# Count matrix of a graph network: eight PSUM banks in turn, bank waits every four parts, one-hots of four parts in one instruction

## The chip, the core and the metric

The kernel runs on one core of a Trainium2 chip. Its engines run their own instruction streams and meet at semaphores: TensorE (PE) multiplies into PSUM, VectorE (DVE) and ScalarE (ACT) do elementwise work, GpSimd (POOL) and SyncE (SP) issue transfers. Each engine has a sequencer, which works off register operations, register loads, waits and branches itself and hands the other instructions to the engine. PSUM has eight banks of 512 fp32 columns. The metric is the time of one execution of the whole program on the device, in microseconds (us).

## The reference

Four graph layers run over the same graph of 6250 nodes and 200,000 edges. What matters here is what they share, the sums over the edges into each node:

```python
edge_index = jnp.stack([src, dst])
h = jnp.maximum(_layernorm(x, axis=-1), 0.0)
x = x + _L0_gnn_ref(h, edge_index, L0_gnn_W, L0_gnn_b)
...
x = x + _L3_gnn_ref(h, edge_index, L3_gnn_W_in, ..., L3_gnn_b_out)

# layer 0:  jax.ops.segment_sum(x[src] @ W + b, dst, num_segments=num_nodes) / degree
# layer 3, three times:  segment_sum(norm * hw[row], col, num_segments=N)
```

In layers 0 and 3 the weight of an edge does not depend on an attribute of the edge. So the kernel makes one matrix that holds, for each pair of nodes, how many edges lead from the one to the other, and both layers multiply with it. The destinations are drawn as 6250 times the square of a uniform number, so low node numbers have far more edges than high ones.

## The kernel before

The program runs in blocks, one after the other: the edges are sorted by source block and destination window (the block "keys"), the count matrix is made (the block "adjacency"), and the layers follow. The change is in the block "adjacency" and in a few steps that prepare its tables in "keys".

**Parts, windows, panels.** The source nodes form NB = 49 blocks of 128. The destination nodes form NW = 25 windows of WD = 256. The sorted edges are cut into T2 = 2792 parts: a part is at most 128 edges with one source block and one destination window. Two windows make a panel of 512 columns, which fills one PSUM bank; a source block has NK = 13 panels, so there are PANELS = 637 of them. The parts are worked off in Q2 = 349 batches of GK = 8.

**DVE** makes the one-hots of a batch (function `hots`): for each part `src_hot` (128 edges by 128 source nodes) and `dst_hot` (128 edges by 256 columns), each a comparison of the constant row `iota_h` with one number of each edge, taken from `lanes`. There is room for HB = 4 batches. It waits for the semaphore `block_mm`, which counts matmuls, until the batch three before is used up, and raises `ends_hot` after each four parts.

**PE** multiplies the two one-hots of each part (function `count`); the product adds the part's counts to 256 columns of a bank. Where these columns are is not known when the program is built: they lie in the table `part_to`, in SBUF. So PE's sequencer loads, for each batch, one number that says how many banks must have been emptied before the last part of the batch may be added (`panels_out`, checked against its bounds), waits for the semaphore `emptied` to reach it, and then loads the eight column numbers of the batch in one register load.

**ACT** empties the banks (function `take`): for each panel its sequencer loads the number of the panel's last part from `panel_end`, waits until `block_mm` has reached it, copies the bank to SBUF as fp16 (`panels`) and then writes zeros over the bank of the panel before, which raises `emptied`. SP sends each copied panel to memory.

Seven banks are used. Within a source block the panel k takes bank k, or k - 7 from the eighth panel on, so ACT's addresses are constants of the program; the number that PE waits for is the panel's running number plus 2.

`turns` unrolls four batches into one pass of a loop; `wait_past` (line 154) is a wait whose number depends on the loop register.

Of the kernel before, what the change touches and what calls it, by code (L numbers as in the profile page):

```python
# [82 lines left out]
HB = 4  # L83
NK = -(-NW // 2)
PANELS = NB * NK
PANEL_BANK = tuple(k if k < 7 else k - 7 for k in range(NK))
BANKS = 7
# [69 lines left out]
def graph_kernel(nc, x_in, src_in, dst_in, e17, e32, w):  # L157
    out_h = w["out"]
    top = ExitStack()
    with top:  # L160
# [499 lines left out]
        ADJ_MADE = 6  # L660
        adj_ctx = ExitStack()
        with adj_ctx:
# [5 lines left out]
            panel_end = accT[64:65, 0:PANELS].bitcast(I32)  # L668
            lanes = tmp("lanes", [P, 2, TP], BF16)
            iota_h = tmp("iota_h", [P, WD], BF16)  # L670

            with ExitStack() as ctx:
# [39 lines left out]
                panel_f = stmp("panel_f", [NB, 2, NW])  # L712
# [8 lines left out]
                def _(g):  # L721
                    g.iota(lane_no[:, :], [[0, 1]], base=0, channel_multiplier=1).then_inc(made.sem, 1)
                    g.iota(iota_h[:, :], [[1, WD]], base=0, channel_multiplier=0,
                           allow_small_or_imprecise_dtypes=True).then_inc(made.sem, 1)
                    g.memset(ones2[:, :], 1.0).then_inc(made.sem, 1)
# [3 lines left out]
                    g.wait_ge(made.sem, m0 + 5)  # L729
# [67 lines left out]
                def place_buckets(v):  # L797
# [28 lines left out]
                    step(v, v.memset(info[:, NW, 2:3], float((PANELS + 2) << 12)))  # L826
# [8 lines left out]
                def place_panels(v):  # L835


                    of_window, panel = panel_i[:, 0, :], panel_i[:, 1, :]
                    link(v, v.tensor_copy(of_window, iota[0:NB, 0:NW]))
                    link(v, v.tensor_scalar(panel, of_window, 1, None, ALU.logical_shift_right))  # L840
                    step(v, v.tensor_scalar(of_window, of_window, 1, 8, ALU.bitwise_and, ALU.logical_shift_left))
                    link(v, v.tensor_copy(panel_f[:, 1, :], panel))
                    step(v, v.tensor_copy(panel_f[:, 0, :], of_window))
                    link(v, v.tensor_scalar(row_no[:, 1:2], row_no[:, 0:1], float(NK), 2.0, ALU.mult, ALU.add))
                    link(v, v.tensor_scalar(til[:, :], panel_f[:, 1, :], row_no[:, 1:2], None, ALU.add))
                    link(v, v.scalar_tensor_tensor(out=panel_f[:, 0, :], in0=panel_f[:, 1, :], scalar=512.0,
                                                   in1=panel_f[:, 0, :], op0=ALU.mult, op1=ALU.add))
                    link(v, v.tensor_scalar(panel_f[:, 1, :], panel_f[:, 1, :], float(BANKS), -512.0 * BANKS,
                                            ALU.is_ge, ALU.mult))
                    link(v, v.tensor_tensor(panel_f[:, 0, :], panel_f[:, 0, :], panel_f[:, 1, :], ALU.add))  # L850
                    link(v, v.scalar_tensor_tensor(out=info[:, 0:NW, 2], in0=til[:, :], scalar=4096.0,
                                                   in1=panel_f[:, 0, :], op0=ALU.mult, op1=ALU.add))
# [196 lines left out]
            with ExitStack() as ctx:  # L1049
                def btmp(name, shape, dt=F32):  # L1050
                    return sbuf(name, shape, dt, ctx)
                src_hot = btmp("src_hot", [P, HB, GK, P], BF16)
                dst_hot = btmp("dst_hot", [P, HB, GK, WD], BF16)
# [12 lines left out]
                def _(v):  # L1066
                    v.memset(no_lanes[:, :], 0.0).then_inc(nothing.sem, 1)

                    def hots(q, turn, r):
                        past(v, block_mm, (q - (HB - 1)) * GK)  # L1070
                        v.sem_inc(passed_v.sem, 1)
                        for j in range(GK):
                            v.tensor_scalar(src_hot[:, r, j, :], iota_h[:, 0:P], lanes[:, 0, dyn(q * GK + j, 1)], None,  # L1073
                                            ALU.is_equal)
                            last = v.tensor_scalar(dst_hot[:, r, j, :], iota_h[:, :], lanes[:, 1, dyn(q * GK + j, 1)], None,  # L1075
                                                   ALU.is_equal)
                            if j % 4 == 3:
                                last.then_inc(ends_hot.sem, 1)
# [1056 lines left out]
```

## Time and profile before

| | |
|---|---|
| time, median of 3 runs | 9552.27 us (9532.85 to 9563.3) |
| profiled execution, its own time | 9577.67 us |
| its span, first to last instruction | 9575.8 us |
| mean granted TensorE clock, share of 2.4 GHz | 0.692 |
| before the block "adjacency" | 884.0 us |
| the block "adjacency" (884 to 1958 us) | 1074.0 us |
| after it, the layers | 7617.8 us |
| busy in the block: DVE, PE, ACT | 1034.3, 662.9, 653.4 us |

The profiled execution is one more run, some 25 us above the median. Busy time leaves out what the sequencers do themselves (register loads, register operations, waits, branches); the profile lists these under an engine's name with a q behind it.

### The profile page before, as it was taken

What the parts mean: (1) busy time and instruction counts of PE and PEld (TensorE: products, weight loads), DVE (VectorE), ACT (ScalarE), POOL (GpSimd) and SP (SyncE); (2) the same over time, 40 slices, a digit from 0 to 9 for tenths busy, and PEclk for the clock granted to TensorE, in tenths of its full rate; (3) what the DMA queues carried; (4) which work ended last, traced back from release to release, by engine and by line L of the source; (5) the groups of instructions that cost most, each with busy time, mean ns of one, the idle gap of its engine ahead of it and who ended that gap; (6) DMA issues with size and microseconds to landing.
All of it is one profiled execution on the core that took longest, in us unless ns stands there. A gap on an engine that the chain in (4) does not pass through costs nothing. (4 is left out here: it accounts for less than half of the span.)

```text
span 9575.8 us, 148104 instructions
## 1 busy us (share of the span) xinstructions
PE 6173.7 (64%) x29799; PEld 4268.2 (45%) x29800; DVE 4848.0 (51%) x20045; ACT 1775.1 (19%) x3492; POOL 3221.2 (34%) x3353
## 2 busy tenths in 40 slices
PE   1512666678544455455445458878888878879999
PEld 0511333356333333333333335555555555568777
DVE  6887999942455555555555543333333333332222
ACT  0002666610111111111111111111111111100000
POOL 0003000000455445545544425555555555500000
PEclk9955555579676766766766666665565566569999
DMA  1051222245322222222222312222222222326666
GB/s 35 1 182 40 75 75 75 75 172 194 75 62 61 60 61 61 61 60 62 61 60 61 56 26 35 34 35 35 35 35 33 34 34 35 33 90 264 238 241 236
DMA packets 1052830, 765.90 MB, mean 80 GB/s; under 512 B 869013, under 2 KB 978277, under 8 KB 1033206
## 3 DMA queue, kind: packets, MB, share of 16 engines
q1 hardware_dynamic: 897158, 511.13, 18.6%
q0 software_dynamic: 131808, 243.11, 10.8%
q10 hardware_dynamic: 23776, 10.58, 0.4%
q8 instruction: 43, 0.70, 0.0%
q14 instruction: 45, 0.37, 0.0%
HBM read 659.36 MB, written 143.22 MB: 84 GB/s over the span
## 5 line engine op out<-in xcount | busy, mean ns | idle before, releaser
L1745 POOL DMA_INDIRECT rows<-node_rows_wide,idx_ring x1612 | 1536.0, 953 | 1531.9 <-DMA idx_ring<-sorted_pairs 1063.6
L1745 POOL DMA_INDIRECT rows<-node_rows,idx_ring x1612 | 1525.6, 946 | 1212.3 <-DMA idx_ring<-src_all 727.7
L1794 PE MATMUL ps_sum<-hots,act_ring 128*97 128x128 f32 x3224 | 701.6, 386 | 1527.4 <-DVE accT L1788 873.4
L1794 PEld LDWEIGHTS ps_sum<-hots,act_ring 128*97 128x97 f32 x3224 | 579.0, 243 | 1872.5 <-DVE accT L1788 1565.2
L1782 DVE TENSOR_SCALAR hots<-iota,lane_all 128x128 f32<-128x128 f32 x1612 | 461.8, 287 | 1823.8 <-remote 1255.8
L1794 PE MATMUL ps_sum<-hots,msg 128*96 128x128 f32 x3224 | 722.9, 399 | 420.8 <-DVE hots L1782 224.9
L1321 PE MATMUL ps_conv<-conv_rows,adj_ring 128*128 128x288 bf16 x7497 | 942.1, 288 | 48.5 <-DMA adj_ring<-adjacency 25.9
L1821 PE MATMUL ps_e<-w1e,aT 128*128 128x384 f32 x1612 | 916.3, 711 | 24.5 <-DVE aT L1856 24.5
L1099 PE MATMUL ps_blocks<-dst_hot,src_hot 128*128 128x256 bf16 x2792 | 659.9, 416 | 410.8 <-ACT ps_blocks L1120 288.2
L1788 DVE TENSOR_TENSOR accT<-accT,ps_sum 97x128 f32 (+1 forms) x3224 | 907.8, 282 | 11.4 <-DVE accT L1788 4.9
L1321 PEld LDWEIGHTS ps_conv<-conv_rows,adj_ring 128*128 128x128 f16 x7497 | 738.3, 99 | 237.2 <-issue 26.7
L1794 PEld LDWEIGHTS ps_sum<-hots,msg 128*96 128x96 f32 x3224 | 625.2, 258 | 450.7 <-DVE accT L1788 361.2
L1901 PEld LDWEIGHTS ps_w<-w2w,hid 97*128 97x128 f32 x3224 | 586.2, 273 | 524.1 <-issue 478.9
L1075 DVE TENSOR_SCALAR dst_hot<-iota_h,lanes 128x256 bf16<-128x256 bf16 x2792 | 792.6, 284 | 0.0
L1073 DVE TENSOR_SCALAR src_hot<-iota_h,lanes 128x128 bf16<-128x128 bf16 x2792 | 705.6, 253 | 30.9 <-PE ps_blocks L1099 22.6
L1856 DVE STREAM_TRANSPOSE aT<-attr_ring 128x128 f32<-128x128 f32 x403 | 125.6, 312 | 1174.9 <-DMA attr_ring<-sorted_attr 1133.2
L1894 PE MATMUL ps_e<-aT,w 18*96 18x512 f32 x806 | 660.1, 911 | 46.9 <-ACT aT L1810 32.4
L1901 PE MATMUL ps_w<-w2w,hid 97*128 97x96 f32 x3224 | 670.6, 374 | 27.5 <-issue 16.3
L1099 PEld LDWEIGHTS ps_blocks<-dst_hot,src_hot 128*128 128x128 bf16 x2792 | 372.2, 133 | 698.7 <-issue 582.4
L1810 ACT ACTIVATE aT<-ps_t 18x512 f32<-18x512 f32 x403 | 235.6, 585 | 1989.5 <-remote 1453.3
L1779 DVE TENSOR_SCALAR hots<-iota,lane_all,gate 128x128 f32<-128x128 f32 x1612 | 569.7, 356 | 14.6
L1821 PEld LDWEIGHTS ps_e<-w1e,aT 128*128 128x128 f32 x1612 | 429.5, 294 | 237.4 <-issue 203.1
(323 smaller groups left out, 6544.8 us busy)
## 6 DMA issues: line engine op xcount, KB each, us to landing
adj_ring<-adjacency SPq DMA_DIRECT2D x144, 2176.0 KB, 7.8
adjacency<-panels SPq DMA_DIRECT2D x588, 128.0 KB, 1.7
idx_ring<-sorted_pairs SPq DMA_DIRECT2D x1612, 1.0 KB
attr_ring<-sorted_attr SPq DMA_DIRECT2D x1612, 16.0 KB
rows<-node_rows_wide,idx_ring POOLq DMA_INDIRECT x1612
attr_ring<-sorted_attr SPq DMA_DIRECT2D x1612, 8.5 KB
rows<-node_rows,idx_ring POOLq DMA_INDIRECT x1612
sorted_attr<-in_edge_attr SPq DMA_DIRECT2D x5, 5000.0 KB
```

The lines of the kernel that those rows point to most:

```text
L1073: v.tensor_scalar(src_hot[:, r, j, :], iota_h[:, 0:P], lanes[:, 0, dyn(q * GK + j, 1)], None, ALU.is_equal)
L1075: last = v.tensor_scalar(dst_hot[:, r, j, :], iota_h[:, :], lanes[:, 1, dyn(q * GK + j, 1)], None, ALU.is_equal)
L1099: pe.matmul(ps_b[:, dyn(at[j], WD)], src_hot[:, r, j, :], dst_hot[:, r, j, :], start=False, stop=True, skip_group_check=True).then_inc(blo ...
L1321: last = pe.matmul(ps[:, d, 0:width], ring[:, c, s * cols + d * P:s * cols + (d + 1) * P], nodes[:, c * CB + s, 0:width], start=(c == 0 an ...
L1745: g.indirect_dma_start(out=rows[:, r, j, 0:width], out_offset=None, in_=table, in_offset=bass.IndirectOffsetOnAxis(ap=idx, axis=0)).then_i ...
L1779: last = v.tensor_scalar(hots[:, r % 2, j, :], iota[:, :], lane, gate[:, r % 3, j:j + 1], ALU.is_equal, ALU.mult)
L1782: last = v.tensor_scalar(hots[:, r % 2, j, :], iota[:, :], lane, None, ALU.is_equal)
L1788: v.tensor_tensor(acc, acc, ps_sum[0:M, ra % 2, j, :], ALU.add).then_inc(added.sem, 1)
L1794: last = pe.matmul(ps_sum[0:M, r % 2, j, :], what(r, j), hots[:, r % 2, j, :], start=True, stop=True)
L1821: last = pe.matmul(ps_e[:, r % 2, c, 0:4 * D], aT[:, r % 2, :], w1e[:, 2 * c:2 * c + 2, :].rearrange("p j d -> p (j d)"), start=True, stop ...
L1894: pe.matmul(ps_e[0:D, r % 2, :], w17[:, :], aT[:, r % 2, :], start=True, stop=True).then_inc(edge_mm.sem, 1)
L1901: last = pe.matmul(ps_w[:, r % 2, j, 0:D], hid[:, r % 2, j * P:(j + 1) * P], w2w[:, :], start=True, stop=True)
```

## The change

It does four things in the block "adjacency".

1. DVE's one-hots of four parts are made by one instruction for each of the two tiles. The four parts lie innermost (`[..., 128, HK]`), `iota_h` repeats each column number four times, and the edges' numbers are read as a row of four that is used again for each column. The form changes from a comparison of a tensor with one number for each partition to a comparison of two tensors.
2. PE reads its operands from these tiles at a step of four elements.
3. PE's number for the wait is loaded for each four parts instead of each eight, and after the load of the eight column numbers instead of ahead of it.
4. All eight banks are used, in turn over the running number of the panel; the number that PE waits for is the running number plus 1. ACT's addresses now depend on the running number: its sequencer loads two column numbers for each panel from a new table, `panel_col`.

```diff
 HB = 4
+HK = 4
-PANEL_BANK = tuple(k if k < 7 else k - 7 for k in range(NK))
-BANKS = 7
+BANKS = 8
...
+            panel_col = accT[96:97, 0:(PANELS // BANKS + 1) * BANKS].bitcast(I32)
-            iota_h = tmp("iota_h", [P, WD], BF16)
+            iota_h = tmp("iota_h", [P, WD, HK], BF16)
...
-                    g.iota(iota_h[:, :], [[1, WD]], base=0, channel_multiplier=0,
+                    g.iota(iota_h[:, :, :], [[1, WD], [0, HK]], base=0, channel_multiplier=0,
                            allow_small_or_imprecise_dtypes=True).then_inc(made.sem, 1)
+                    g.wait_ge(made.sem, m0 + 2)
+                    g.iota(panel_col, [[0, PANELS // BANKS + 1], [2 * WD, BANKS]], base=0, channel_multiplier=0)\
+                        .then_inc(made.sem, 1)
...
-                src_hot = btmp("src_hot", [P, HB, GK, P], BF16)
-                dst_hot = btmp("dst_hot", [P, HB, GK, WD], BF16)
+                src_hot = btmp("src_hot", [P, HB, GK // HK, P, HK], BF16)
+                dst_hot = btmp("dst_hot", [P, HB, GK // HK, WD, HK], BF16)
...
-                        for j in range(GK):
-                            v.tensor_scalar(src_hot[:, r, j, :], iota_h[:, 0:P], lanes[:, 0, dyn(q * GK + j, 1)], None,
-                                            ALU.is_equal)
-                            last = v.tensor_scalar(dst_hot[:, r, j, :], iota_h[:, :], lanes[:, 1, dyn(q * GK + j, 1)], None,
-                                                   ALU.is_equal)
-                            if j % 4 == 3:
-                                last.then_inc(ends_hot.sem, 1)
+                        for n in range(GK // HK):
+                            lane = [lanes[:, k, dyn(q * GK + n * HK, HK)].unsqueeze(1) for k in range(2)]
+                            v.tensor_tensor(src_hot[:, r, n, :, :], iota_h[:, 0:P, :],
+                                            lane[0].to_broadcast([P, P, HK]), ALU.is_equal)
+                            v.tensor_tensor(dst_hot[:, r, n, :, :], iota_h[:, :, :],
+                                            lane[1].to_broadcast([P, WD, HK]), ALU.is_equal).then_inc(ends_hot.sem, 1)
...
-                        panels_out = pe.value_load(part_to[0:1, 1, dyn(q * GK + GK - 1, 1)], min_val=2, max_val=PANELS + 2)
-                        pe.wait_ge(emptied.sem, panels_out)
-                        pe.sem_inc(passed_t.sem, 1)
                         at = nc.values_load_multi_w_load_instructions(
                             part_to[0:1, 0, dyn(q * GK, GK)], [PE], min_val=0, max_val=BANKS * 2 * WD - WD,
                             skip_runtime_bounds_check_because="a window's columns in one of the banks")[1]
                         for j in range(GK):
-                            if j % 4 == 0:
-                                past(pe, ends_hot, q * (GK // 4) + j // 4 + 1)
-                            pe.matmul(ps_b[:, dyn(at[j], WD)], src_hot[:, r, j, :], dst_hot[:, r, j, :],
+                            if j % HK == 0:
+                                empty = pe.value_load(part_to[0:1, 1, dyn(q * GK + j + HK - 1, 1)], min_val=1,
+                                                      max_val=PANELS + 1)
+                                pe.wait_ge(emptied.sem, empty)
+                                pe.sem_inc(passed_t.sem, 1)
+                                past(pe, ends_hot, q * (GK // HK) + j // HK + 1)
+                            pe.matmul(ps_b[:, dyn(at[j], WD)], src_hot[:, r, j // HK, :, j % HK],
+                                      dst_hot[:, r, j // HK, :, j % HK],
...
+                    def column(panel):
+                        return nc.values_load_multi_w_load_instructions(
+                            panel_col[0:1, dyn(panel, 1)], [ACTE], min_val=0, max_val=(BANKS - 1) * 2 * WD,
+                            skip_runtime_bounds_check_because="the banks in turn")[1][0]
...
                             end = a.value_load(panel_end[0:1, dyn(i * NK + k, 1)], min_val=1, max_val=T2)
+                            col = column(i * NK + k)
+                            old = column(i * NK + k - 1) if k > 0 or not isinstance(i, int) else None
```

The steps of `place_panels` in the block "keys" are rewritten so that the table holds the new bank and the new number: twelve small instructions on [49, 25] numbers instead of eleven.

**PE, the start of a batch in the loop, before.** The first row sets the address of the load. L1090 is the load of the number for the bank wait, with a register operation and a bounds check behind it; L1093 is the load of the eight columns; L154 and L1099 ISA set the addresses of waits and matmuls.

```order
L1090 ISA
L1090 TENSOR_LOAD accT
L1090 ISA x2
L1093 ISA [waits emptied]
L1093 TENSOR_LOAD accT
L154 ISA
L1099 ISA [waits ends_hot]
L1099 MATMUL ps_blocks<-dst_hot,src_hot 128x256
```

**The same place in the change.** L1091 is the load of the eight columns, L1096 the load for the bank wait, L1101 the matmul.

```order
L1091 ISA
L1091 TENSOR_LOAD accT
L1096 ISA
L1096 TENSOR_LOAD accT
L1096 ISA x2
L154 ISA [waits emptied]
L1101 ISA [waits ends_hot]
L1101 MATMUL ps_blocks<-dst_hot,src_hot 128x256
```

The load of the columns has moved from behind the bank wait to ahead of it.

**PE, the middle of a batch, before.** These rows stand between the fourth and the fifth matmul.

```order
L1099 ISA
L1099 MATMUL ps_blocks<-dst_hot,src_hot 128x256
L154 REGISTER_ALU
L1099 ISA [waits ends_hot]
L1099 MATMUL ps_blocks<-dst_hot,src_hot 128x256
```

**The same place in the change.**

```order
L1101 ISA
L1101 MATMUL ps_blocks<-dst_hot,src_hot 128x256
L1096 ISA
L1096 TENSOR_LOAD accT
L1096 ISA x2
L154 REGISTER_ALU [waits emptied]
L1101 ISA [waits ends_hot]
L1101 MATMUL ps_blocks<-dst_hot,src_hot 128x256
```

A second load with its address, its register operation, its bounds check and its wait stands here now.

**ACT, one panel in the loop, before.** L1115 copies the bank, L1120 writes the zeros.

```order
L1110 ISA
L1110 TENSOR_LOAD accT
L1110 ISA x2
L1115 ACTIVATE panels<-ps_blocks 128x512 [waits panel_out1,block_mm]
L1119 REGISTER_ALU
L1120 ACTIVATE ps_blocks<-zeros 128x512 [waits panel_kept]
```

**The same place in the change.** L1124 is the copy, L1128 the zeros, L1111 a load from `panel_col`.

```order
L1118 ISA
L1118 TENSOR_LOAD accT
L1118 ISA x2
L1111 ISA
L1111 TENSOR_LOAD accT x2
L1124 ISA [waits panel_out1,block_mm]
L1124 ACTIVATE panels<-ps_blocks 128x512
L1127 REGISTER_ALU
L1128 ISA [waits panel_kept]
L1128 ACTIVATE ps_blocks<-zeros 128x512
```

Each panel has two more loads, ahead of the wait for its matmuls, and an address operation for each of the two activations. On DVE the 16 comparisons of a batch become four, of 128x512 and 128x1024 in turn.

## Rows read from the trace of the kernel before

**Rows 1.** Stretch, length; PE, PEld, DVE, ACT, POOL busy us; clock; DMA share, GB/s

```profile
884.00:1958.00 1074.00, 662.90 (x2799) 373.12 (x2799) 1034.34 (x5585) 653.36 (x1273) 60.34 (x40) 0.50 0.22 76
```

**Rows 2.** DVE's and ACT's lines: ns min/median/max, first and last start us

```profile
L1073 DVE TENSOR_SCALAR src_hot<-iota_h,lanes x2792: 235/249/683, 884.0 to 1948.8; 128x128 bf16<-128x128 bf16 x200
L1075 DVE TENSOR_SCALAR dst_hot<-iota_h,lanes x2792: 267/281/710, 884.0 to 1949.0; 128x256 bf16<-128x256 bf16 x200
L1120 ACT ACTIVATE ps_blocks<-zeros x636: 595/596/612, 895.8 to 1952.7; 128x512 f32<-128x512 f32 x159
```

**Rows 3.** Who waited for whom, 884 to 1958 us: total us, times, longest us

```profile
PEld ps_blocks L1099 <- issue: 582.4, 363, 3.4
...
PE ps_blocks L1099 <- ACT ps_blocks L1120: 288.2, 242, 2.5
PE ps_blocks L1099 <- DVE dst_hot L1075: 101.7, 102, 2.9
DVE src_hot L1073 <- PE ps_blocks L1099: 22.6, 72, 0.5
```

**Rows 4.** Timeline of PE in two stretches: start us, us, [idle before, releaser]

```profile
1402.03 1.89 PE L1099 MATMUL ps_blocks<-dst_hot,src_hot 128*128 128x256 bf16 x8 [1.34 <-ACT ps_blocks L1120]
1404.85 1.89 PE L1099 MATMUL ps_blocks<-dst_hot,src_hot 128*128 128x256 bf16 x8 [0.93 <-ACT ps_blocks L1120]
1407.69 1.88 PE L1099 MATMUL ps_blocks<-dst_hot,src_hot 128*128 128x256 bf16 x8 [0.96 <-DVE dst_hot L1075]
1410.49 1.88 PE L1099 MATMUL ps_blocks<-dst_hot,src_hot 128*128 128x256 bf16 x8 [0.92 <-DVE dst_hot L1075]
1413.94 1.89 PE L1099 MATMUL ps_blocks<-dst_hot,src_hot 128*128 128x256 bf16 x8 [1.56 <-ACT ps_blocks L1120]
...
1953.14 1.89 PE L1099 MATMUL ps_blocks<-dst_hot,src_hot 128*128 128x256 bf16 x8 [1.15 <-ACT ps_blocks L1120]
1955.91 1.89 PE L1099 MATMUL ps_blocks<-dst_hot,src_hot 128*128 128x256 bf16 x8 [0.88 <-issue]
```

**Rows 5.** PE's sequencer between the batches at 1402.03 and 1404.85, by line

```profile
L1090 PEldq FUSED_REGOPS  x2: 69/110/151, 1403.0 to 1403.5; - x2
L1090 PEldq TENSOR_LOAD <-accT x1: 303/303/303, 1403.1 to 1403.1; - x1
L1090 PEldq SEQ_ASSERT  x1: 18/18/18, 1403.7 to 1403.7; - x1
...
L1092 PEldq EVENT_SEMAPHORE  x1: 51/51/51, 1403.8 to 1403.8; - x1
...
L1093 PEldq FUSED_REGOPS  x1: 37/37/37, 1403.9 to 1403.9; - x1
L1093 PEldq TENSOR_LOAD <-accT x1: 589/589/589, 1404.0 to 1404.0; - x1
```

**Rows 6.** The same two loads of PE's sequencer over the whole execution

```profile
L1090 PEldq TENSOR_LOAD <-accT x349: 302/305/986, 884.1 to 1954.4; - x175
...
L1093 PEldq TENSOR_LOAD <-accT x349: 586/593/1854, 885.3 to 1955.2; - x175
```

**Rows 7.** ACT's sequencer, two panels in a row, 1402.9 to 1404 us

```profile
L1110 ACTq TENSOR_LOAD <-accT x2: 273/275/277, 1403.1 to 1403.9; - x2
...
L1119 ACTq ALU_OP  x2: 35/36/38, 1402.9 to 1403.7; - x2
```

**Rows 8.** Groups of DVE, two tensors compared in fp32: busy us, mean ns

```profile
L776 DVE TENSOR_TENSOR keys<-keys 128x1024 f32<-128x1024 f32 x116 | 142.1, 1225 | 63.9 <-ACT keys L1041 60.5
...
L776 DVE TENSOR_TENSOR keys<-keys 128x512 f32<-128x512 f32 x110 | 76.5, 696 | 1.7
```

**Rows 9.** Group of PE with operands at a step of 196 elements

```profile
L1010 PE MATMUL ps_counts<-shared 128*49 128x25 bf16 x1568 | 151.1, 254 | 134.9 <-DVE shared L794 134.9
```

**Rows 10.** DVE's first comparison of the block "keys", 160 to 192 us

```profile
L922 DVE TENSOR_SCALAR keys<-ends_k 128x1568 int32<-128x1568 int32 x1 | 1.0, 977 | 20.3 <-DMA ends_k<-in_dst 20.3
```

More of the change, by code:

```diff
@@ L728, in _ @@
                            allow_small_or_imprecise_dtypes=True).then_inc(made.sem, 1)
-                    g.wait_ge(made.sem, m0 + 5)
+                    g.wait_ge(made.sem, m0 + 6)
                     g.affine_select(out=before2[:, :], in_=before2[:, :], compare_op=ALU.is_gt, fill=0.0,
@@ L825, in place_buckets @@
                     step(v, v.memset(info[:, NW, 1:2], float(NB << WB)))
-                    step(v, v.memset(info[:, NW, 2:3], float((PANELS + 2) << 12)))
+                    step(v, v.memset(info[:, NW, 2:3], float((PANELS + 1 << 12) + PANELS % BANKS * 2 * WD)))
                     link(v, v.tensor_scalar(row_no[:, 1:2], row_no[:, 0:1], float(1 << WB), None, ALU.mult))
@@ L840, in place_panels @@
                     link(v, v.tensor_scalar(panel, of_window, 1, None, ALU.logical_shift_right))
[L841 to L852, printed above, removed]
+                    step(v, v.tensor_scalar(of_window, of_window, 1, LOG_P + 1, ALU.bitwise_and, ALU.logical_shift_left))
+                    link(v, v.tensor_copy(til[:, :], panel))
+                    link(v, v.tensor_scalar(row_no[:, 1:2], row_no[:, 0:1], float(NK), None, ALU.mult))
+                    link(v, v.tensor_scalar(til[:, :], til[:, :], row_no[:, 1:2], None, ALU.add))
+                    link(v, v.tensor_copy(panel, til[:, :]))
+                    link(v, v.tensor_scalar(panel, panel, BANKS - 1, LOG_P + 2, ALU.bitwise_and, ALU.logical_shift_left))
+                    link(v, v.tensor_tensor(panel, panel, of_window, ALU.bitwise_or))
+                    link(v, v.tensor_copy(panel_f[:, 0, :], panel))
+                    link(v, v.tensor_scalar(til[:, :], til[:, :], 1.0, 4096.0, ALU.add, ALU.mult))
+                    link(v, v.tensor_tensor(info[:, 0:NW, 2], til[:, :], panel_f[:, 0, :], ALU.add))
                 def describe_tiles(v):
@@ L1113, in take @@
                                 a.wait_ge(panel_out[k].sem, i * 16)
-                            bank = PANEL_BANK[k] * 2 * WD
-                            a.activation(panels[:, k, 0:PANEL_COLS[k]], ps_b[:, bank:bank + PANEL_COLS[k]],
+                            a.activation(panels[:, k, 0:PANEL_COLS[k]], ps_b[:, dyn(col, PANEL_COLS[k])],
                                          ACT.Copy).then_inc(panel_kept.sem, 1)
                             if k > 0 or not isinstance(i, int):
-                                old = PANEL_BANK[k - 1] * 2 * WD
                                 a.wait_ge(panel_kept.sem, i * NK + k)
-                                a.activation(ps_b[:, old:old + 2 * WD], none, ACT.Copy).then_inc(emptied.sem, 1)
+                                a.activation(ps_b[:, dyn(old, 2 * WD)], none, ACT.Copy).then_inc(emptied.sem, 1)
                     take(0)
```

4 lines of the change are left out of this document (2 added, 2 removed).

## The prediction

> **What bounds the kernel now.** I first read the busy time of the stretch that the change touches: 1074.0 us for 349 batches, so 3.08 us for one. DVE is busy 1034.3 us of it, PE 662.9, ACT 653.4, and the granted clock is 0.50, which is the lower level, 1.2 GHz [rows 1]. Read by itself, that says DVE: 96%. But this view leaves out what sequencers do, and here that decides.
>
> The waits come next. DVE waited for PE 72 times, 22.6 us in all [rows 3], which is near once in each of the 87 passes of the loop of four batches. DVE waits for PE only when its store of four batches is full, so DVE is the one that runs ahead. PE's rows name ACT as the releaser 242 times (288.2 us) and DVE 102 times (101.7 us) [rows 3]. Whether these are true waits, the timeline tells. The batches at 1402.03, 1404.85, 1407.69 and 1410.49 begin 2.82, 2.84 and 2.80 us apart, with an idle time of 0.92 to 0.96 whoever is named [rows 4]. The last batch begins 2.77 us behind the one before it, with 0.88 us idle [rows 4], when DVE's last comparison had begun at 1949.0 and ACT's last zeros at 1952.7 [rows 2]. With nobody left to wait for, the step is the same. So PE needs 2.8 us for a batch by itself, though its eight matmuls take 1.89.
>
> What fills the rest is in the sequencer's rows between two batches [rows 5]: the address at 1403.0, the load of the bank number at 1403.1 (303 ns), a register operation at 1403.5 (151 ns), the check at 1403.7, the semaphore at 1403.8, the next address at 1403.9, the load of eight columns at 1404.0 (589 ns), and the first matmul at 1404.85 [rows 4]. They stand one behind the other, and no matmul of the next batch is handed over meanwhile. This is the idle time of the weight loads that the waits call issue, 582.4 us [rows 3]. At a loop's turn the step is 3.45 us (1410.49 to 1413.94), 0.63 more [rows 4]; over four batches the mean is 2.98. DVE, at just under 3 us a batch, is close behind, but PE's sequencer is the bound.
>
> **The change part by part.** *The second bank number.* The block of rows from the address at 1403.0 to the next address at 1403.9 (address, load, register operation, check, semaphore) took 0.9 us [rows 5]. It now stands twice in each batch, the second time in the middle, where before there was only a wait. It lies on the path that sets the end of the stage: 349 times 0.9 is 314 us. The load itself is steady, 305 ns in the median of 349 [rows 6]. The bounds: with the durations alone, 69, 303, 151, 18 and 51 ns [rows 5], it would be 0.59 us and 207 us; with starts rounded to a tenth it can be 1.0 us and 349 us. I take 0.9, since the gaps between the rows are there in each batch.
>
> The Trainium skill (DMA: Bandwidth & Descriptors, section "Latency and other measured facts") gives a load of this kind a floor of about 600 ns. The trace differs: one number took 305 ns, eight took 593 [rows 6], so the measurement decides. By that figure, as an estimate, the added block would be 1.2 us and the sum 419 us.
>
> *The wait itself.* It now asks for a bank emptied eight panels ago where it asked for six, asks each four parts, and the load of the columns no longer stands behind it. What can it give back? PE's idle times with a named releaser sum to 288.2 + 101.7 = 389.9 us in 344 gaps [rows 3]. At the bare 0.88 us of the last batch [rows 4] they would be 303 us. Of the 87 us left, the 86 turns of the loop at 0.63 us are 54 and stay. So at most 33 us are true waits, for ACT and DVE together. Bounds 0 and 33 us; I take off 16.
>
> *The one-hots.* Sixteen comparisons become four. No row has this form. From below: the medians 249 and 281 ns for 128 and 256 numbers [rows 2] make 217 ns fixed and 0.25 ns a number, so 345 + 473 ns for four parts, 1.6 us a batch. From above: two fp32 tensors took 696 ns at 512 numbers and 1225 at 1024 [rows 8], so 3.84 us a batch. PE will need 3.08 + 0.9 - 0.05 = 3.93 us, so both ends lie under its sequencer and the saving is worth nothing, beyond what the wait's 33 us already hold. I need not choose. If that cover were gone, DVE at the upper end would be slower than its 2.96 us (1034.3 / 349) now.
>
> *ACT.* Its sequencer works off a panel in 0.8 us where nothing holds it (line 1119 at 1402.9 and 1403.7), with one load of 275 ns [rows 7]. Two more loads of that length and three address operations of about 0.1 us bring it to some 1.7 us. PE ends a panel each 349 x 3.93 / 637 = 2.15 us. So ACT has 0.4 us to spare and costs nothing; behind its waiting sequencer stand only its own zeros, and PE now needs these two panels later. Thin panels come faster, and the eight banks even that out.
>
> *PE's step of four elements.* Below: nothing, since the matmuls of a batch (1.89 us) lie beside the sequencer. Above: in the products with a step of 196 elements one pair of 49 weight columns and 25 moving columns took 151.1 / 1568 = 96 ns [rows 9], 1.3 ns a column. At that rate a part (128 + 256 columns) takes 0.50 us and a batch 4.0, just over the sequencer's 3.93. A step of four is nearer to the dense rows, so I take nothing.
>
> The Trainium skill (SBUF — State Buffer, the note on cachelines) says that reads keep full speed if at least two fall in each line of 16 bytes. At four 2-byte elements two do, so by that rule the step is free, while that of 196 is not; no run here shows the step of four yet.
>
> *The rest.* POOL's longer table and the new one are made before a comparison that waits 20.3 us for a transfer anyway [rows 10]. One more clearing matmul and one more small step in place_panels are below 1 us together, left out.
>
> **The sum.** 314 - 16 = 298 us: the stage goes from 1074 to 1372 us. The profiled execution had 9577.67 us of its own, so 9876; it lies 25.4 us above the median of the runs, and against these I forecast 9552.3 + 298 = **9850 us**, 3.1% slower. Nothing after the stage changes.
>
> **The rivals.**
> A, faster: the added loads lie beside the matmuls after all, since PE's engine has matmuls queued while the sequencer loads; then DVE's saving counts, and the stage falls to PE's present step, 349 x 2.98 = 1040 us, so 34 us less: 9518. For it speaks DVE's 96% [rows 1]. Against it, the first matmul of a batch begins only when the loads have ended [rows 4, 5]. It decides where the added block costs less than 0.1 us a batch.
> B, half the price: the two loads that now follow each other without a wait overlap. The second then costs only the slope, (593 - 305) / 7 = 41 ns a number [rows 6], and 0.32 us of the 0.9 go: 202 - 16 = 186 us, 9738. Against it, each step of [rows 5] starts when the one before has ended.
> C, PE's reads: at 0.50 us a part the engine needs 349 x 4.0 = 1396 us, with 54 us of loop turns 1450, so 376 more: 9928. For it only [rows 9], at a far longer step.
> D, ACT becomes the bound: if its loads could not run beside its activations, a panel would take 1.7 + 2 x 0.6 [rows 2] = 2.9 us, and 637 of them 1847 us, so 773 more: 10325. Against it, two panels stand 0.8 us apart now [rows 7], less than their two activations of 0.6 us each.
> E, no change: gains of A and a price of about 0.1 us a batch cancel.
>
> **How the numbers follow.** My forecast has 0.70, A 0.06, B 0.10, C 0.08, D 0.03, E 0.03. Its own bounds are 207 - 33 = 174 us and 349 us, so 9726 to 9901. The range takes in B and reaches up to C: 9726 to 9935; A, D and E, 12 in 100, stay out. Faster by over 0.3% (29 us, about what a measurement of this kernel can tell from no change) is A, 0.06; within it E, 0.03; slower all others, 0.91.
>
> **What would show it.** In the profile after, the stage should end some 300 us later, PE's matmuls should come in fours, about 2 us apart, with the idle time before them put down to issue or to whoever was last, and the loads of one number should be 698 at about 305 ns. DVE should be busy far less than 96% and wait for PE. I am wrong if fours begin less than 1.6 us apart (the loads overlap), if the matmuls of a four lie more than 0.4 us apart (the reads are slow), or if PE's gaps follow ACT's zeros directly (ACT is the bound).

## The result and the profile after

| | before | after |
|---|---|---|
| time, median of 8 runs each | 9554.56 us | 9860.76 us (9841.53 to 9902.41) |
| ratio, 95% interval | | 1.0325 (1.0306 to 1.0345) |
| profiled execution, its own time | 9577.67 us | 9904.99 us |
| first to last start of the count's matmuls | 887.1 to 1957.4 us | 887.9 to 2280.2 us |

The change makes the kernel 306 us slower, against 298 forecast. In the profiled executions the block's matmuls take 1392.3 us where they took 1070.3, so 322 of the 327 us between the two executions lie in the block, and what lies before and behind it differs by 5 us. The block's matmuls (first and last start at the end of the line's numbers), before and in the change:

```profile
L1099 PE MATMUL ps_blocks<-dst_hot,src_hot x2792: 278/421/421, 887.1 to 1957.4; 128*128 128x256 bf16 x200
```

```profile
L1101 PE MATMUL ps_blocks<-dst_hot,src_hot x2792: 397/407/421, 887.9 to 2280.2; 128*128 128x256 bf16 x200
```

The stretch of the block in the change, as in [rows 1] (the columns are the same):

```profile
884.00:2283.00 1399.00, 760.65 (x2800) 330.93 (x2800) 692.08 (x1399) 677.61 (x1273) 69.75 (x41) 0.50 0.17 59
```

No engine is busy for more than 55% of it. DVE fell from 1034.3 us to 692.1, the granted clock is the same 0.50, and yet the stretch is longer. The waits of the change in that stretch, to be held against [rows 3]:

```profile
PEld ps_blocks L1101 <- issue: 985.7, 697, 3.6
DVE src_hot L1076 <- PE ps_blocks L1101: 693.4, 341, 4.4
ACT panels L1124 <- PE ps_blocks L1101: 692.7, 582, 17.4
PE ps_blocks L1101 <- DVE dst_hot L1078: 327.6, 266, 3.1
PE ps_blocks L1101 <- issue: 170.8, 308, 1.6
PE ps_blocks L1101 <- ACT ps_blocks L1128: 137.1, 120, 1.8
```

Both others now wait for PE: DVE 693.4 us where it was 22.6, ACT 692.7. The weight loads' idle time put down to issue has grown from 582.4 to 985.7 us, 697 times, which is once for each four parts (698) less the first. The 266 idle times of PE that name DVE aren't waits for DVE: an engine that waits nearly once a batch (341 times for 349) for its store to come free has its one-hots ready. This is the trap of the view, that a gap which the sequencer made is put down to the last semaphore that was raised. The sequencer's own rows decide it, since a wait that holds shows as a late start of the row that carries it. In the kernel before, the row with the wait for one-hots started more than 0.05 us late 15 times in 698, 17.1 us in all and each time before 939 us, and the row with the bank wait 11 times in 349, 2.7 us in all. In the change, 698 of each, they sum to 0 and 0.1 us.

The timeline of PE, as in [rows 4], over four batches with one turn of the loop:

```profile
1591.52 1.09 PE L1101 MATMUL ps_blocks<-dst_hot,src_hot 128*128 128x256 bf16 x4 [1.57 <-DVE dst_hot L1078]
1593.02 1.08 PE L1101 MATMUL ps_blocks<-dst_hot,src_hot 128*128 128x256 bf16 x4 [0.41 <-issue]
1595.39 1.08 PE L1101 MATMUL ps_blocks<-dst_hot,src_hot 128*128 128x256 bf16 x4 [1.29 <-DVE dst_hot L1078]
...
1599.16 1.08 PE L1101 MATMUL ps_blocks<-dst_hot,src_hot 128*128 128x256 bf16 x4 [1.20 <-ACT ps_blocks L1128]
...
1603.01 1.09 PE L1101 MATMUL ps_blocks<-dst_hot,src_hot 128*128 128x256 bf16 x4 [1.20 <-ACT ps_blocks L1128]
1604.50 1.09 PE L1101 MATMUL ps_blocks<-dst_hot,src_hot 128*128 128x256 bf16 x4 [0.40 <-DVE dst_hot L1078]
1607.33 1.08 PE L1101 MATMUL ps_blocks<-dst_hot,src_hot 128*128 128x256 bf16 x4 [1.75 <-DVE dst_hot L1078]
```

A batch begins at 1591.52, 1595.39, 1599.16, 1603.01 and 1607.33: 3.87, 3.77, 3.85 and, over the loop's turn, 4.32 us apart, 3.95 in the mean. The forecast said 3.93. The sequencer's rows between 1601.0 and 1605.0 us, as in [rows 5] (each row: duration in ns min/median/max, first and last start):

```profile
L1091 PEldq FUSED_REGOPS  x1: 65/65/65, 1601.1 to 1601.1; - x1
L1091 PEldq TENSOR_LOAD <-accT x1: 598/598/598, 1601.2 to 1601.2; - x1
...
L1096 PEldq FUSED_REGOPS  x4: 51/101/151, 1601.9 to 1603.8; - x4
L1096 PEldq TENSOR_LOAD <-accT x2: 302/304/305, 1602.0 to 1603.5; - x2
L1096 PEldq SEQ_ASSERT  x2: 18/18/18, 1602.6 to 1604.1; - x2
...
L1099 PEldq EVENT_SEMAPHORE  x2: 51/51/51, 1602.7 to 1604.1; - x2
```

The load of the columns runs from 1601.2 to 1601.8, and only then come the next address (1601.9), the load of the bank number (1602.0), the check (1602.6), the semaphore (1602.7) and the first matmul (1603.01). The second block stands in the middle of the batch: load at 1603.5, check and semaphore at 1604.1, fifth matmul at 1604.50. Each row of the sequencer begins when the one before it has ended; only the engine's first four matmuls run beside the second block.

### The profile page after: what moved, and what is told of

Its sections match the earlier page's. It is cut to its first block and busy times, and to the rows that moved or that the text cites. A ratio compares the mean times of both kernels' runs of the same rounds, so it can differ in the third digit from the quotient of the medians.

```text
span 9903.2 us, 144750 instructions
## 1 busy us (share of the span) xinstructions
PE 6288.8 (64%) x29800; PEld 4234.1 (43%) x29801; DVE 4496.1 (45%) x15858; ACT 1798.7 (18%) x3492; POOL 3229.7 (33%) x3354
## 5 line engine op out<-in xcount | busy, mean ns | idle before, releaser
L1101 PE MATMUL ps_blocks<-dst_hot,src_hot 128*128 128x256 bf16 x2792 | 757.3, 407 | 635.4 <-DVE dst_hot L1078 327.6
L1101 PEld LDWEIGHTS ps_blocks<-dst_hot,src_hot 128*128 128x128 bf16 x2792 | 329.9, 118 | 1062.9 <-issue 985.7
L1076 DVE TENSOR_TENSOR src_hot<-iota_h,lanes 128x512 bf16<-128x512 bf16 x698 | 297.4, 426 | 693.4 <-PE ps_blocks L1101 693.4
L1848 ACT ACTIVATE th<-z,half_gb 128x4 f32<-128x4 f32 x403 | 119.8, 297 | 2125.4 <-issue 1109.9
```

Of the source, the lines that this page charges most:

```text
L1076: v.tensor_tensor(src_hot[:, r, n, :, :], iota_h[:, 0:P, :], lane[0].to_broadcast([P, P, HK]), ALU.is_equal)
L1101: pe.matmul(ps_b[:, dyn(at[j], WD)], src_hot[:, r, j // HK, :, j % HK], dst_hot[:, r, j // HK, :, j % HK], start=False, stop=True, skip_gr ...
```

## The experiments

Times are medians; each ratio is to the kernel before on the same chip (its medians there were 9542.09, 9535.1 and 9546.47 us for the first, second and third four of the kernels), with its 95% interval. "Stage" is the time from the first to the last start of the count's matmuls in the profiled execution (1070.3 us in the kernel before, 1392.3 in the change).

**One part of the change at a time.** First the change with the bank number loaded and waited for once a batch again:

```diff
+                        empty = pe.value_load(part_to[0:1, 1, dyn(q * GK + GK - 1, 1)], min_val=1, max_val=PANELS + 1)
+                        pe.wait_ge(emptied.sem, empty)
+                        pe.sem_inc(passed_t.sem, 1)
                         for j in range(GK):
                             if j % HK == 0:
-                                empty = pe.value_load(part_to[0:1, 1, dyn(q * GK + j + HK - 1, 1)], min_val=1,
-                                                      max_val=PANELS + 1)
-                                pe.wait_ge(emptied.sem, empty)
-                                pe.sem_inc(passed_t.sem, 1)
```

> The change, but with PE's bank number loaded and waited for once in each batch of eight parts. Sequencer theory: the 349 added blocks of load, register operation, check and semaphore at 0.9 us are gone, 314 us; PE's batch takes 2.8 to 3.0 us again, so 9540 to 9600 us, the upper end if ACT's longer sequencer work (637 panels at 1.66 us, 1057 us) becomes the bound. Rival, reads at a step of four elements: PE's operands are the same as in the change, so 9860 us. Rival, ACT's loads and the banks in turn: they stay, so 9860 us.

Measured: 9560.42 us, ratio 1.0011 (0.9993 to 1.003), stage 1081.1 us. Without its third part the change makes no difference that can be told.

The counterpart is the kernel before with only that part added:

```diff
-                        panels_out = pe.value_load(part_to[0:1, 1, dyn(q * GK + GK - 1, 1)], min_val=2, max_val=PANELS + 2)
-                        pe.wait_ge(emptied.sem, panels_out)
-                        pe.sem_inc(passed_t.sem, 1)
...
                             if j % 4 == 0:
+                                empty = pe.value_load(part_to[0:1, 1, dyn(q * GK + j + 3, 1)], min_val=2,
+                                                      max_val=PANELS + 2)
+                                pe.wait_ge(emptied.sem, empty)
+                                pe.sem_inc(passed_t.sem, 1)
```

> The kernel before, with only the bank number loaded and waited for each four parts and behind the load of the columns, as in the change; one-hots, operands, banks and ACT as before. Sequencer theory: 349 x 0.9 = 314 us more, 9850 to 9890 us. Both rivals (reads at a step of four, ACT's loads): nothing that they name is in it, so 9555 us.

Measured: 9849.15 us, ratio 1.0304 (1.0276 to 1.0332), stage 1391.1 us. The whole loss is this part's. By the ratio it is 290 us and by the medians (9849.15 - 9542.09) 307, so 0.83 to 0.88 us for each of the 349 added blocks; by the stage (1391.1 - 1070.3) it is 321, so 0.92.

Then the kernel before with each of the other two parts alone. The one-hots of four, with PE's reads at a step of four:

```diff
+                        for n in range(GK // HK):
+                            lane = [lanes[:, k, dyn(q * GK + n * HK, HK)].unsqueeze(1) for k in range(2)]
+                            v.tensor_tensor(src_hot[:, r, n, :, :], iota_h[:, 0:P, :],
+                                            lane[0].to_broadcast([P, P, HK]), ALU.is_equal)
...
-                            pe.matmul(ps_b[:, dyn(at[j], WD)], src_hot[:, r, j, :], dst_hot[:, r, j, :],
+                            pe.matmul(ps_b[:, dyn(at[j], WD)], src_hot[:, r, j // HK, :, j % HK],
+                                      dst_hot[:, r, j // HK, :, j % HK],
```

> The kernel before, with only the one-hots of four parts at once, which PE reads at a step of four elements. Sequencer theory: PE's sequencer stays the bound, DVE's saving is worth at most the 33 us of waits, 9520 to 9555 us. Rival, reads at a step of four: slower, up to 9860 us if they made the whole loss. Reading by busy time (DVE 96% is the bound): the stage falls to what PE's matmuls or ACT's panels need, 660 us, so some 9140 us.

Measured: 9532.65 us, ratio 0.9988 (0.9966 to 1.0009), stage 1054.5 us.

The eight banks in turn, with ACT's two loads for each panel:

```diff
-BANKS = 7
+BANKS = 8
...
+                            col = column(i * NK + k)
+                            old = column(i * NK + k - 1) if k > 0 or not isinstance(i, int) else None
...
-                            a.activation(panels[:, k, 0:PANEL_COLS[k]], ps_b[:, bank:bank + PANEL_COLS[k]],
+                            a.activation(panels[:, k, 0:PANEL_COLS[k]], ps_b[:, dyn(col, PANEL_COLS[k])],
```

> The kernel before, with only the eight banks in turn and ACT's two more loads for each panel; PE waits once in each batch. Sequencer theory: ACT's sequencer takes 1.66 us a panel, 1057 us in all, beside PE's 1040, so close to no change: 9540 to 9600 us. Rival, ACT's loads and the banks in turn made the loss: 9860 us. Rival, reads at a step of four: not in it, 9555 us.

Measured: 9572.08 us, ratio 1.0037 (1.002 to 1.0053), stage 1096.6 us. DVE's saving alone, in the kernel with the one-hots of four, is worth 16 us of the stage and can't be told in the time; that is about the 17.1 us of waits for one-hots in the kernel before, of which none is left in that trace. ACT's two loads were not quite free by themselves: 0.37%, some 35 us. The traces show why. With the two loads, each source block takes 22.0 us from ACT's first copy to that of the next, with hardly any spread from the third block on, where the kernel before takes 21.4 in the mean: 46 times 0.6 us are about the 26 us by which the stage grew. The change with the wait once a batch goes at the same 22.0 us from its fourth block on (stage 1081.1 us), so in both of them ACT's sequencer is the bound, by a little, and in the last experiment by far.

**What the added block consists of.** In the change, the bounds check of the bank number (a register operation of 151 ns and the assert of 18 ns) is replaced by a mask:

```diff
-                                empty = pe.value_load(part_to[0:1, 1, dyn(q * GK + j + HK - 1, 1)], min_val=1,
-                                                      max_val=PANELS + 1)
+                                empty = nc.values_load_multi_w_load_instructions(
+                                    part_to[0:1, 1, dyn(q * GK + j + HK - 1, 1)], [PE], min_val=1, max_val=PANELS + 1,
+                                    skip_runtime_bounds_check_because="a count of panels")[1][0] & 1023
```

> The change, with the check of the bank number's bounds (a register operation and an assertion, 0.29 us with their gaps) replaced by a mask, one register operation of about 0.09 us; the numbers are the same. Sequencer theory: 698 x 0.19 = 135 us less than the change, 9715 to 9740 us. Rivals (reads, ACT): 9860 us.

Measured: 9739.03 us, ratio 1.02 (1.0174 to 1.0226), stage 1245.3 us. Some 120 us of the time go with 698 checks (3.25% less 2.0%), and 147 us of the stage, so 0.17 to 0.21 us for each. The mask that stands in their place:

```profile
L1099 PEldq ALU_OP  x698: 32/32/39, 884.8 to 2131.1; - x175
```

By the durations the exchange would save 151 + 18 - 32 = 137 ns. From the start of the first of these rows to the semaphore's it is 0.29 us in the mean in the change and 0.09 with the mask, so 0.20 us, or 136 us for 698: again the gaps count. No load, wait or transfer was taken away here: the stage follows the instructions of PE's sequencer.

**Can the second load be saved?** If sequencer time is what counts, the kernel before should gain from one load of nine numbers (eight columns and the bank number) in place of two loads, once DVE is also faster. Three kernels: that alone (the diff), with the one-hots of four, and with the eight banks too.

```diff
-            part_to = accT[0:1, 0:2 * T2].bitcast(I32).rearrange("p (c t) -> p c t", c=2)
+            part_to = accT[0:1, 0:Q2 * (GK + 1)].bitcast(I32)
...
-                        panels_out = pe.value_load(part_to[0:1, 1, dyn(q * GK + GK - 1, 1)], min_val=2, max_val=PANELS + 2)
-                        pe.wait_ge(emptied.sem, panels_out)
+                        *at, empty = nc.values_load_multi_w_load_instructions(
+                            part_to[0:1, dyn(q * (GK + 1), GK + 1)], [PE], min_val=0, max_val=BANKS * 2 * WD - WD,
+                            skip_runtime_bounds_check_because="a window's columns in one of the banks, and a count of panels")[1]
+                        pe.wait_ge(emptied.sem, nc.s_assert_within(empty, 2, PANELS + 2))
...
```

> The kernel before, with the bank number stored behind the eight columns of its batch, so that one load of nine numbers fetches all; check and wait once in each batch. Sequencer theory: a load of one number (0.36 us with its gap) and an address (0.13) go, some 0.04 come, so PE's batch falls by 0.4 us to about 2.5; then DVE is the bound with 2.96 us a batch, 1034 us for the stage, 9515 to 9535 us: little gain. If the loads were not on PE's path: 9555 us.

> The same with the one-hots of four parts at once as well. Sequencer theory: DVE needs 1.9 us a batch, PE's sequencer 2.4 to 2.6 with the loop's turn, 349 of them 840 to 905 us, so 170 to 230 us less than before: 9325 to 9390 us, while each half alone gives at most 40. If DVE alone were the bound: as with the one-hots of four alone. If the reads at a step of four cost as much as in the steps of 196 (0.5 us a part): 9850 us or more.

> The load of nine numbers and the one-hots of four, with the eight banks in turn and ACT's two more loads for each panel. Sequencer theory: PE and DVE as in the version without the banks in turn, but ACT's sequencer needs 1.66 us for each of 637 panels, 1057 us, and is now the bound: 9520 to 9570 us, so ACT's loads, hidden in the change, cost 150 to 200 us here. If ACT's loads were free: 9325 to 9390 us.

Measured: 9847.63 us, ratio 1.031 (1.028 to 1.034); 9814.56, 1.0294 (1.0259 to 1.033); 9818.99, 1.0296 (1.027 to 1.0322). All three are misses, some 250 to 425 us above the upper ends of what was expected. The step that failed was the length of the load, taken from the slope of [rows 6] (41 ns a number, so about 0.63 us for nine). Line 1091 of the first of them, over the whole execution:

```profile
L1091 PEldq TENSOR_LOAD <-accT x349: 845/2307/6957, 883.9 to 2240.0; - x175
```

Nine numbers took 2307 ns in the median, with a least of 845. In order of time, every fourth load took 856 ns in the median and the three others 2325 to 2369. The batches' numbers lie 36 bytes apart there, so every fourth address is a multiple of 16 bytes, counted from the table's start. That suggests the address; the number of registers was a rival, and so was the place in the loop, which also comes round every four batches. The next kernel differs from the first of these in the table alone, with each batch 64 bytes behind the one before:

```diff
-            part_to = accT[0:1, 0:Q2 * (GK + 1)].bitcast(I32)
+            part_to = accT[0:1, 0:Q2 * 2 * GK].bitcast(I32)
...
-                            part_to[0:1, dyn(q * (GK + 1), GK + 1)], [PE], min_val=0, max_val=BANKS * 2 * WD - WD,
+                            part_to[0:1, dyn(q * 2 * GK, GK + 1)], [PE], min_val=0, max_val=BANKS * 2 * WD - WD,
```

> The kernel before, with one load of nine numbers for each batch (eight columns and the bank number) as in the miss above, but the table laid out so that each batch begins 64 bytes behind the one before. If the address made that load slow, all 349 loads take about 0.85 us, PE's step falls from 2.8 to about 2.5 us a batch, DVE's 2.96 us a batch become the bound, and the time stays near that of the kernel before: 9515 to 9535 against some 9540. If the number of registers makes it slow, the loads take 2.3 us again and the time is 9815 to 9850.

Measured: 9481.45 us, ratio 0.9937 (0.9918 to 0.9956), stage 1015.3 us. Its line 1091, and the stretch of its block (columns as in [rows 1]):

```profile
L1091 PEldq TENSOR_LOAD <-accT x349: 837/847/2802, 884.0 to 1899.3; - x175
```

```profile
884.00:1905.00 1021.00, 662.82 (x2799) 357.70 (x2799) 1019.43 (x5586) 653.51 (x1273) 62.31 (x41) 0.50 0.24 80
```

The load is 847 ns in the median of 349, at each place in the loop, so the address it was; the ninth number costs 0.25 us even so, where eight took 593 ns [rows 6]. DVE is now busy 1019.4 of 1021.0 us: here, and not in the kernel before, DVE bounds the block: it waits for PE no more, and the row with PE's wait for one-hots is late 208 times, 57 us in all. The time lies some 34 us under the expected range. I had expected no gain, since DVE's 2.96 us a batch seemed to leave none. But the block took 3.08 us a batch, and DVE's own work fits into 2.92 (1019.4 / 349): the difference is the 55 us that the stage lost. DVE's saving should count only from here on, and the same kernel with the one-hots of four puts that to the test:

> The same, and the one-hots of four parts at once. With the load of nine at 0.85 us, PE's sequencer needs some 2.5 us a batch and 0.6 more at a loop's turn, DVE 1.9 us: the block falls from 1074 to some 930 to 960 us, and the time to 9380 to 9430, the first gain from the one-hots. If the load takes 2.3 us again, 9815 to 9850; if something other than the loads keeps the step at 2.8 us, 9520 to 9550.

Measured: 9437.95 us, ratio 0.9901 (0.9865 to 0.9937), stage 962.7 us: 2.76 us a batch, where 2.65 stood behind the expectation, so the time is a little above its range. What the 0.1 us is was not looked for. Of the saving on DVE, 53 us of the stage now count. The next one has no second load at all: the bank number stays in the upper bits of the batch's eighth column, and PE's sequencer takes the two apart in registers, with no bounds check.

```diff
-                        panels_out = pe.value_load(part_to[0:1, 1, dyn(q * GK + GK - 1, 1)], min_val=2, max_val=PANELS + 2)
-                        pe.wait_ge(emptied.sem, panels_out)
-                        pe.sem_inc(passed_t.sem, 1)
-                        at = nc.values_load_multi_w_load_instructions(
-                            part_to[0:1, 0, dyn(q * GK, GK)], [PE], min_val=0, max_val=BANKS * 2 * WD - WD,
+                        *at, last = nc.values_load_multi_w_load_instructions(
+                            part_to[0:1, dyn(q * GK, GK)], [PE], min_val=0, max_val=BANKS * 2 * WD - WD,
...
+                        pe.wait_ge(emptied.sem, (last >> 12) & 1023)
+                        pe.sem_inc(passed_t.sem, 1)
```

> The kernel before with eight numbers for each batch and no second load at all: the bank number sits in the upper bits of the eighth column, and the sequencer takes the two apart by a shift and masks. One-hots of four at once. The load takes 0.59 us, three register operations some 0.1 us each: PE's step is some 2.3 to 2.5 us, the block some 860 to 930 us, the time 9330 to 9400. If register operations cost more than a load of one number saves (0.3 us), the time lies above that of the run with nine aligned numbers.

Measured: 9333.48 us, ratio 0.9783 (0.9761 to 0.9805), stage 871.9 us: 2.2% faster than the kernel before, the best of all. Its PE, in a stretch without a loop's turn but for the last step:

```profile
1378.52 2.00 PE L1101 MATMUL ps_blocks<-dst_hot,src_hot 128*128 128x256 bf16 x8 [0.35 <-ACT ps_blocks L1123]
1381.04 2.01 PE L1101 MATMUL ps_blocks<-dst_hot,src_hot 128*128 128x256 bf16 x8 [0.52 <-issue]
1383.43 2.01 PE L1101 MATMUL ps_blocks<-dst_hot,src_hot 128*128 128x256 bf16 x8 [0.39 <-issue]
1386.20 2.00 PE L1101 MATMUL ps_blocks<-dst_hot,src_hot 128*128 128x256 bf16 x8 [0.76 <-issue]
```

The batches are 2.39 to 2.52 us apart (2.77 at the turn), where [rows 4] had 2.80 to 2.84 (3.45). The last kernel adds the eight banks in turn to it, with ACT's two loads for each panel:

> The same with the eight banks in turn and the two more loads of ACT for each panel. ACT's sequencer took 1.66 us a panel in the change; 637 panels are 1057 us, more than PE then needs (860 to 930). So ACT becomes the bound of the block, at some 1060 to 1090 us, and the time is 9530 to 9570, near no change. If ACT's loads can be hidden here too, it is the time of the run without them, 9330 to 9400.

Measured: 9547.76 us, ratio 1.0006 (0.9987 to 1.0025), stage 1079.9 us: all of the gain is gone. ACT's timeline there:

```profile
1486.10 0.60 ACT L1125 ACTIVATE panels<-ps_blocks 128x512 f16 x1 [1.34 <-PE ps_blocks L1102]
...
1487.70 0.60 ACT L1125 ACTIVATE panels<-ps_blocks 128x512 f16 x1 [0.52 <-PE ps_blocks L1102]
...
1489.37 0.60 ACT L1125 ACTIVATE panels<-ps_blocks 128x512 f16 x1 [0.58 <-PE ps_blocks L1102]
...
1491.03 0.60 ACT L1125 ACTIVATE panels<-ps_blocks 128x512 f16 x1 [0.57 <-issue]
...
1492.68 0.60 ACT L1125 ACTIVATE panels<-ps_blocks 128x512 f16 x1 [0.57 <-issue]
...
1508.12 0.60 ACT L1125 ACTIVATE panels<-ps_blocks 128x512 f16 x1 [1.34 <-PE ps_blocks L1102]
```

The copies come 1.60 to 1.67 us apart, whoever is named, and from the first panel of one source block (1486.10) to that of the next (1508.12) it is 22.0 us; 49 such blocks are 1079, the whole stage. ACT's sequencer is the bound here, with its engine busy 679 us of 1096.

## Why the prediction was right

**What bounds the kernel: right.** It was PE's sequencer, not DVE, in spite of 96%. Making DVE a third less busy alone moved nothing that the time shows (ratio 0.9988), and taking 698 register operations and asserts out of the changed kernel's sequencer moved 120 us. Of the 1070 us before, PE's sequencer spent only 20 on waits for others, and none on DVE after 939 us.

**The added block, 0.9 us: right in mechanism and size.** The part alone gave 0.83 to 0.88 us a block and the profiled execution of the change 322 / 349 = 0.92. From its address row to the row behind its semaphore it takes 0.91 us in the median of the change's loop, 0.95 in the mean. The lower bound of 0.59, the bare durations, would have been wrong: the gaps between the rows count.

**The give-back of 16 us: about right, and nearly all of it DVE's.** The waits that held PE's sequencer (late rows, as above) sum to 19.8 us before and to 0.1 in the change; what was given back lies inside the bounds of 0 and 33. Only 2.7 us of them were for banks, so the eighth bank and the later bank wait had next to nothing to give; 17.1 us were for one-hots. The parts don't add up to the last microsecond: 349 blocks at 0.95 us less 20 make some 310 us, and the stage grew by 322. Where the 12 us lie was not looked for.

**DVE's saving, nothing: right.** Its bounds were 1.6 and 3.84 us a batch; these are the two lines in the change, 698 times each:

```profile
L1076 DVE TENSOR_TENSOR src_hot<-iota_h,lanes x698: 361/421/836, 884.4 to 2266.6; 128x512 bf16<-128x512 bf16 x175
L1078 DVE TENSOR_TENSOR dst_hot<-iota_h,lanes x698: 676/684/1096, 884.7 to 2266.9; 128x1024 bf16<-128x1024 bf16 x175
```

The medians make 1.1 us for four parts (421 + 684 ns) and 2.2 a batch, but the records of DVE overlap a little: its busy time is 692.1 / 349 = 1.98 us a batch, near the lower bound. In the kernel before they overlap far more, since eight times 249 + 281 ns would be 4.2 us where a batch took 2.96. So the lower bound, worked out from those medians, was not one; nothing hung on it. From 512 to 1024 numbers the time of one grows by 263 ns, half of the 529 of the fp32 form [rows 8]. The Trainium skill (VectorE: DVE Perf Modes, section "The perf-mode tier table") gives two tensors of two bytes twice the rate of fp32; the trace agrees, with a row of four numbers used again as the second tensor.

**ACT, hidden: right here, but not with a faster PE.** Its sequencer needs 1.66 us a panel with nothing else in the way (1.7 was estimated), under the 2.19 us in which PE now ends one (1392.3 / 637). With a faster PE the same loads cost 208 us of the stage (1079.9 - 871.9), as the last experiment shows.

**PE's step of four, nothing: right for the time, but not for the reason given.** The matmuls of a four are (1.09 - 0.407) / 3 = 0.23 us apart, where the dense ones were (1.89 - 0.421) / 7 = 0.21 [rows 4]. This 0.02 lies beside the sequencer. What is behind it follows in the last section.

**The rivals.** A (the loads lie beside the matmuls) and B (they overlap) fall by the sequencer's rows, each of which begins when the one before has ended, and by the time; C by the 0.23 us; D by ACT's 582 waits for PE and its 1.66 us a panel. (The 0.8 us between two panels that stood against D is the distance of two register operations; the copies themselves came no closer than 0.99 us before, which is still less than two activations of 0.6 each.) One of my own signs was set wrongly: I wrote that fours less than 1.6 us apart would mean overlapping loads. The second four of a batch begins 1.49 us behind the first, with no overlap: the sequencer had handed over the first four matmuls and began the second block (its load at 1603.5) while they ran. Before, the fifth matmul came 0.84 us behind the first (4 x 0.21). So only some 0.65 us of a block show between the fours and the rest at the batch's start; the batch's step of 3.77 to 3.87 us was the number to name.

## What to carry to other kernels

Where no engine's busy share explains a stage, or an engine at 96% is the one that runs ahead, read the sequencers' rows: register loads, checks and address operations of an engine add up one behind another, and a finer-grained wait pays for each number that it loads: here 0.9 us for each of 349, against 2.7 us of bank waits in all that it could have saved. Price a sequencer's block from start to start of its rows, pack what it needs into as few aligned loads as possible, and only then make the other engines faster; here the same one-hots gave nothing before and were part of 2.2% after. A cost that is hidden behind the bound (ACT's two loads) is due as soon as the bound moves.

## What was not expected of the hardware

**The address of a register load.** Eight numbers at addresses 32 bytes apart took 593 ns [rows 6], nine at 64 bytes apart 847, nine at 36 bytes apart 2307 in the median, with 856 at the multiples of 16 bytes. ACT's loads of one number, at each multiple of 4 bytes in turn, took 278 in the median of 637 in the kernel before. The Trainium skill (DMA: Bandwidth & Descriptors, section "Latency and other measured facts") names one floor of about 600 ns; the loads of one number lie at half of it. A multiple of 8 is not enough for nine numbers: the loads 8 bytes behind a multiple of 16 took 2351 ns in the median. Whether eight numbers need 16 bytes as well was not tried.

**Operands at a step of four do not use the full clock.** In the block of the kernel before the clock was at the lower level nearly throughout [rows 1], but at times, and more often in the fastest kernel, at the upper one. First the kernel before, near the block's start: a row of the timeline of PE, and then the stretch around it (columns as in [rows 1]; the clock is the third number from the end):

```profile
890.72 0.64 PE L1099 MATMUL ps_blocks<-dst_hot,src_hot 128*128 128x256 bf16 x4 [1.15 <-DVE dst_hot L1075]
```

```profile
889.50:891.50 2.00, 0.71 (x5) 0.38 (x4) 2.00 (x9) 0.34 (x1) 2.00 (x2) 1.00 0.01 4
```

The same of the fastest kernel, where the clock was full between 1386.20 and 1388.20 us and at half between 1376.15 and 1378.16:

```profile
1376.15:1378.16 2.01, 2.01 (x8) 0.97 (x8) 1.47 (x3) 1.56 (x4) 0.00 (x0) 0.50 0.38 130
...
1386.20:1388.20 2.00, 2.00 (x8) 0.92 (x8) 1.46 (x3) 1.02 (x3) 0.00 (x0) 1.00 0.19 66
```

Four dense matmuls took 0.64 us at the upper level where they take 1.03 at the lower, so the clock makes them faster. Eight with a step of four took 2.00 us at either level, 0.23 a matmul. It is the same over the whole block of the fastest kernel: the starts are 0.23 us apart in the median, for the 600 matmuls under the upper level as for the 2192 under the lower. The Trainium skill (SBUF — State Buffer, the note on cachelines) says that reads keep full speed with at least two in each line of 16 bytes, as a step of four two-byte elements has them. At 1.2 GHz that nearly holds (0.23 us against 0.21); at 2.4 GHz these rows differ from it (0.64 us for four dense matmuls, 0.23 for each with the step). Whether the weights or the moving columns hold it back is open.
